# Forgetting attention: the second round's maxima of the first half of tokens are taken before the second half of tokens is prepared

**Trace summary.** One profiled execution on the slowest core, in us unless ns is written; L12 is line 12 of the kernel. 1 busy time (PEld: TensorE's weight loads), 2 busy tenths in 40 slices (PEclk: granted clock), 3 DMA queues, 4 the chain that ended last, 5 costly groups with the idle time before them and its releaser, 6 DMA issues.

```text
span 916.1 us, 11549 instructions; the slowest of 8 cores (909.2 to 916.1 us)
## 1 busy us (share of the span) xinstructions
PE 804.0 (88%) x3968; PEld 413.3 (45%) x3996; DVE 566.3 (62%) x1705; ACT 326.1 (36%) x670; POOL 299.2 (33%) x232
## 2 busy tenths in 40 slices
PE   6889888787978989989999998886889979999876
PEld 3456456565655434444433333343334334434343
DVE  1776599998986673752442356576888442532466
ACT  2343624343330111013243362353455662423223
POOL 0002477777664670841000500200000013434320
PEclk9999899999999999999999999998999998999989
DMA  8201500000000600004000041133003000000200
GB/s 239 70 1 30 172 0 2 1 1 1 2 1 1 197 1 1 0 1 119 1 1 0 5 81 28 27 73 59 1 29 129 1 2 0 1 0 1 84 7 7
DMA packets 16628, 31.56 MB, mean 34 GB/s; under 512 B 4926, under 2 KB 13486, under 8 KB 15150
## 3 DMA queue, kind: packets, MB, share of 16 engines
q1 hardware_dynamic: 15802, 30.72, 12.4%
q0 software_dynamic: 768, 0.10, 0.1%
HBM read 28.91 MB, written 1.70 MB: 33 GB/s over the span
## 4 chain that ended last, share of the span: by engine, by line
PE 58%; DVE 23%; issue 8%; POOL 4%; ACT 4%; DMA 2%; POOLq 0%; DVEq 0%; SPq 0%; ACTq 0%
PE banks L1511 7%; PE banks L1526 5%; DVE work L937 5%; PE banks L2310 4%; DVE late_weights L2151 4%; PE banks L2354 3%; PE banks L2311 3%; PE banks L1947 3%; PE banks L1925 3%; PE banks L1906 2%; PE banks L633 2%; PE banks L647 2%; PE banks L1389 2%; PE banks L1158 2%; PE banks L1122 2%
## 5 line engine op out<-in xcount | busy, mean ns | idle before, releaser
L1029 POOL TENSOR_TENSOR work<-work 128x1024 f32<-128x1024 f32 x62 | 120.0, 1966 | 51.4 <-DVE work L1003 42.6
L2151 DVE TENSOR_REDUCE late_weights<-banks 128x1 f32<-128x512 f32 (+3 forms) x192 | 95.1, 550 | 19.6 <-PE banks L1908 14.5
L1973 ACT ACTIVATE work<-banks 128x1024 f32<-128x1024 f32 (+3 forms) x96 | 73.7, 809 | 63.1 <-PE banks L1927 47.6
L937 DVE SCALAR_TENSOR_TENSOR work<-banks,work 128x1024 f32<-128x1024 f32 x64 | 76.6, 1214 | 16.8 <-PE banks L713 8.9
L1577 ACT ACTIVATE work<-banks,expert_weights 128x512 f32<-128x512 f32 x68 | 46.3, 685 | 92.4 <-PE banks L1511 92.3
L1511 PE MATMUL banks<-xT,expert_weights 128*128 128x512 f32 x136 | 75.3, 638 | 0.7 <-ACT work L1577 0.7
L647 PE MATMUL banks<-constants,work 128*128 128x128 f32 x512 | 72.6, 289 | 3.7 <-DVE expert_weights L951 3.6
L243 POOL TENSOR_TENSOR rstd<-variance_eps,constants 128x4 f32<-128x4 f32 (+1 forms) x17 | 16.9, 997 | 178.0 <-DVE variance_eps L227 178.0
L647 PEld LDWEIGHTS banks<-constants,work 128*128 128x128 f32 x512 | 64.2, 150 | 19.8 <-issue 9.7
L2275 POOL DMA_DIRECT2D work<-late_weights x24 | 12.6, 532 | 182.7 <-DVE late_weights L2148 160.1
L713 PE MATMUL banks<-work 128*128 128x512 bf16 x112 | 37.8, 411 | 31.1 <-DVE work L937 28.6
(11 more groups left out here) (348 smaller groups left out, 1540.8 us busy)
## 6 DMA issues: line engine op xcount, KB each, us to landing
expert_weights<-in_e_w SPq DMA_DIRECT2D x2, 2176.0 KB
late_weights<-in_t_tw SPq DMA_DIRECT2D x1, 2048.0 KB, 9.9
work<-split_q SPq DMA_DIRECT2D x32, 64.0 KB
expert_weights<-in_t_tw SPq DMA_DIRECT2D x1, 2048.0 KB, 7.6
work<-split_k SPq DMA_DIRECT2D x8, 192.0 KB
expert_weights<-in_e_wg SPq DMA_DIRECT2D x1, 1152.0 KB, 6.3
expert_weights<-in_e_wu SPq DMA_DIRECT2D x1, 1152.0 KB, 8.6
expert_weights<-in_e_wd SPq DMA_DIRECT2D x1, 1152.0 KB, 10.9
```

What stands on the lines that cost most here:

```text
L937: dve.scalar_tensor_tensor(out=weights, in0=net.pairs[(2, 0)[h % 2]][:, :], scalar=8.0, in1=weights, op0=ALU.is_gt, op1=ALU.mult).then_inc ...
L1029: return engine.tensor_tensor(out=e, in0=bc(fx[:, h, :], 2, PKEYS), in1=bc(ed[:, PH + h, :], 1, PKEYS), op=ALU.mult)
L1973: act.activation(self.e[:, n % 2, 2 * pair:2 * pair + 2, lo:GW], net.pairs[2 + pair][:, :].rearrange("p (q t) -> p q t", q=2)[:, :, lo:GW] ...
L2151: dve.reduce_max(self.m[:, r, 2 * it + half, h:h + 1], bank[:, 0:width], AX.X).then_inc(net["f_unit_read"], 1)
```

**Old kernel.**

| | us |
|---|---|
| time, median of 3 runs (lowest, highest) | 920.47 (919.51, 920.82) |
| the profiled execution's own time | 917.87 |
| span of its slowest core | 916.1 |
| PE busy in the span | 804.0 (88%) |
| DVE busy in the span | 566.3 (62%) |
| ACT busy in the span | 326.1 (36%) |

**Computes.**

```python
q = (x @ Wq).reshape(b, n, h, hd).transpose(0, 2, 1, 3)
k = (x @ Wk).reshape(b, n, h, hd).transpose(0, 2, 1, 3)
v = (x @ Wv).reshape(b, n, h, hd).transpose(0, 2, 1, 3)
log_f = jax.nn.log_sigmoid(x @ Wf).transpose(0, 2, 1)
c = jnp.cumsum(log_f, axis=-1)
scores = jnp.einsum('bhid,bhjd->bhij', q, k) * scale
scores = scores + c[..., :, None] - c[..., None, :]
scores = jnp.where(causal, scores, NEG)
attn = jax.nn.softmax(scores, axis=-1)
out = jnp.einsum('bhij,bhjd->bhid', attn, v)
return out.transpose(0, 2, 1, 3).reshape(b, n, d) @ Wo
```

**Modification.** The 20 units of the third block and its turn (units 34 to 53) move from steps 5 and 6 to steps 2 to 4, in banks of their own ring, and the second half's projection waits for them instead of for the first 34. The preparation moves one to two steps later. The fourth block's turn comes at its end and not three units after it, so that it is unit 67. By step 8 67 units are due and not 64; from step 14 on the plan is as before.

```diff
--- before.py
+++ after.py
@@ -1643,11 +1643,13 @@
     BLOCKS, STEPS = 8, 48
     DECAY, MAXIMA, ROWS = 64, 96, P
 
-    LEAD, DELAY = 34, 3
-    DUE = ((4, 34), (6, 54), (8, 64), (10, 78), (14, 104), (21, 137), (28, 170), (35, 199), (36, 200))
+    LEAD, AHEAD = 34, 54
+    DELAYS = {1: 0, 3: 0}
+    DELAY = 3
+    DUE = ((1, 34), (4, 54), (6, 54), (8, 67), (9, 68), (14, 104), (21, 137), (28, 170), (35, 199), (36, 200))
     SCALES = (float(FD) ** -0.5, 1.0)
 
-    LEAD_BANKS, RING_BANKS, PV_BANK, LAST_BANK = (2, 3, 0), (1, 0, 3), 2, 3
+    LEAD_BANKS, AHEAD_BANKS, RING_BANKS, PV_BANK, LAST_BANK = (2, 3, 0), (3, 0, 1), (1, 0, 3), 2, 3
     PREP_BANKS = ({"q": 0, "k": 2, "z": 3, "v": 0}, {"q": 3, "k": 0, "z": 1, "v": 3})
     QK_CASTS, CASTS, RESTS = 6, 9, 6
     STACK_DMAS = {(0, 0): 16, (0, 1): 14, (1, 0): 16, (1, 1): 14}
@@ -1658,9 +1660,9 @@
     GELU_ACT = {12: ("cast0", "abs"), 14: ("cast1", "softplus"), 16: ("cast2", "f0"), 18: ("f1",), 20: ("f2",)}
     GELU_DVE = {13: ("rest0",), 15: ("rest1", "scan"), 17: ("sub0", "values"), 19: ("sub1",)}
     GELU_UNITS = {**{c: (2, 2) for c in range(24, 32)}, 32: (1, 0), 33: (0, 1)}
-    MAIN_PE = {1: ("forth",), 2: ("project",), 4: ("values",)}
-    MAIN_ACT = {1: ("xT",), 3: ("cast0", "abs"), 4: ("cast1", "softplus"), 5: ("cast2", "f0"), 6: ("f1",), 7: ("f2",)}
-    MAIN_DVE = {3: ("rest0",), 4: ("values",), 5: ("rest1", "scan"), 6: ("sub0",), 7: ("sub1",)}
+    MAIN_PE = {1: ("forth",), 4: ("project",), 5: ("values",)}
+    MAIN_ACT = {1: ("xT",), 4: ("cast0", "abs"), 5: ("cast1", "softplus"), 6: ("cast2", "f0"), 7: ("f1",), 8: ("f2",)}
+    MAIN_DVE = {4: ("rest0",), 5: ("rest1", "scan", "values"), 6: ("sub0",), 7: ("sub1",)}
 
     def __init__(self, net):
         self.net = net
@@ -1720,7 +1722,7 @@
             plan.append(row)
             for b in range(self.BLOCKS):
                 end = max(k for k, x in enumerate(rows) if x[0] == b)
-                if i == min(end + (0 if b == 1 else self.DELAY), len(rows) - 1):
+                if i == min(end + self.DELAYS.get(b, self.DELAY), len(rows) - 1):
                     turns.append(len(plan))
                     plan.append((b, None, None, None))
         return plan, turns
@@ -1790,7 +1792,7 @@
             pe.wait_ge(net["w4_loaded"], 16 * 6)
             net.group_start(pe, 4, g)
             if g:
-                pe.wait_ge(net["f_unit_read"], self.LEAD)
+                pe.wait_ge(net["f_unit_read"], self.AHEAD)
             pe.matmul(net.bank[banks["q"]], self.wq, xg, start=True, stop=True).then_inc(net["f_qk"], 1)
             pe.matmul(net.bank[banks["k"]], self.wk, xg, start=True, stop=True).then_inc(net["f_qk"], 1)
             pe.matmul(net.bank[banks["z"]][0:16, :], self.wf, xg, start=True, stop=True).then_inc(net["f_z"], 1)
@@ -1853,11 +1855,11 @@
             if self.slot_ended(n):
                 uses.append(("slot", self.slot(n - 2)))
         uses.append(("slot", self.slot(self.STEPS - 1)))
-        banks, last, turn = {}, {}, 0
+        banks, last, turn, second = {}, {}, 0, False
         for use in uses:
-            ring = self.LEAD_BANKS if use[0] == "unit" and use[1] < self.LEAD else self.RING_BANKS
-            if use == ("unit", self.LEAD):
-                last, turn = {}, 0
+            if not second and (use[0] == "slot" or use[1] == self.AHEAD):
+                last, turn, second = {}, 0, True
+            ring = self.RING_BANKS if second else self.AHEAD_BANKS if use[1] >= self.LEAD else self.LEAD_BANKS
             bank = ring[turn % len(ring)]
             if ("unit", len(self.plan) - 1) in banks:
                 bank = self.LAST_BANK
@@ -1872,8 +1874,10 @@
         bank, before = self.banks[use]
         if before is not None:
             pe.wait_ge(net["f_unit_read" if before[0] == "unit" else "f_normed"], before[1] + 1)
-        elif use[0] == "unit":
-            g = use[1] >= self.LEAD
+        elif use[0] == "unit" and self.LEAD <= use[1] < self.AHEAD:
+            net.group_start(pe, 4, 1)
+        else:
+            g = use[0] == "slot" or use[1] >= self.AHEAD
             if bank == self.PREP_BANKS[g]["v"]:
                 pe.wait_ge(net["f_v_copied"], g + 1)
             if bank == self.PREP_BANKS[g]["k"]:
```

**Predicted.** The prediction took VectorE to bound the layer between 592 and 634 us. About 10 us of its idle time removed, less 4.5 and 2.5 us, gave 3 us gained: 917.4 us, between 913.0 and 920.9.

**After the run.** New time over old: 1.0058, so slower.

| | before | changed |
|---|---|---|
| median of the executions, us | 919.14 | 921.88 |
| ratio, 95% interval | | 1.0058 [1.0039, 1.0077] |
| span of the slowest core in the profiled execution, us | 916.1 | 920.2 |

What follows compares the result with a forecast made beforehand.

Steps and rivals of the forecast that it cites:

- the sum: Between 592 and 634 us: about 10 us of VectorE idle removed, less 4.5 and 2.5 us given back, 3 us gained.
- Step 8's wait of 5.5 us for the third block's maxima goes away: At step 8, maxima sent long before remove TensorE's 5.5 us DMA wait and about 1 us of slow restart.
- About 3.5 us of VectorE's first gap of 6.58 us is filled: From 594 to 600.52 us, the third block's units in steps 2 to 4 fill about 3.5 of 6.6 us.
- 4.5 us without work around the projection: Projection waits for the last of the 20 units; VectorE then has nothing until the first rest, 4.5 us lost.
- 2.5 us of gaps in the chain of casts and sums: Steps 5 and 6, without units: casts, scan and sums hand over between ScalarE and VectorE, 2.5 us of gaps.
- Net 3 us gained: Over the whole change: 10 - 4.5 - 2.5 = 3 us gained.
- The late stack as the way to slower: Decay rows 5 us later hold the fifth block's first unit; gain and 2 us more lost, 922.5 us; slower: chance 0.16.
- Everything from step 14 on is the same, so the shift reaches the end: From step 14 on: order unchanged, both engines eight or nine tenths busy in slices 29 to 31, so the shift should last.

**Why the prediction was wrong.**

**The main cause** is two new waits of TensorE for stacked rows that are not yet in place, about equal in weight; the sum had neither. The larger: the second half is prepared behind the third block's 20 units, so its projection starts 21.3 us after the layer's start where it started 8.2, and its first parts (bfloat16 pieces of its queries and keys) leave for DRAM 10.7 us later on average and 12.9 on the slowest core. From there to the whole round-0 stack in place (queries, keys and decay rows of the second half) are some 23 to 25 us of transport (613.46 to 636.52 us on the slowest core). In the kernel before there were 31.6 us from the first parts to the fifth block's first unit, which needs that stack, and the last rows were issued 20.3 us behind the first parts:

```profile
600.51 0.60 SPq L2218 DMA_DIRECT2D split_q<-expert_weights  x1
...
620.80 2.94 SPq L2255 DMA_DIRECT2D work<-work  x3
...
632.11 0.38 PE L1906 MATMUL banks<-work 96*128 96x512 bf16 x1
```

Now the unit comes due before the stack is in place and waits at the head of TensorE's queue: 2.4 us on the slowest core of one profile of the changed kernel, 4.0 us on that of the other, 2.0 to 3.2 us on two or three more cores, and 0.5 us or nothing on the rest. With that stack filled from the first half's parts, which are ready early, and all else as in the changed kernel, the ratio to the kernel before fell from 1.0057 to 1.0024 and the slowest core by 3.9 us, from 921.0 to 917.1. That this is the wait, and not also the transfers taken out of a busy stretch, was not separated.

**The second wait.** The third block's first unit was moved to step 2 without a look at its own inputs, the stack of round 1, which is sent only from the layer's start: 1.6 to 3.1 us of waiting on every core. With one transfer in front of it replaced by a memset the wait fell from 2.3 to 1.2 us on average, the slowest core by 2.9 us, and the ratio was 1.0026; with that and the early stack it was 0.9997 [0.9978, 1.0016]. So the loss goes when the first wait is gone and the second shorter; the lower granted clock that follows them was not taken away by itself.

**Step by step:**

- *Step 8's wait of 5.5 us for the third block's maxima goes away.* Right: no such wait is left, and the maxima are sent 8.5 us earlier on average.
- *About 3.5 us of VectorE's first gap of 6.58 us is filled.* Too large: on the slowest core nothing was filled. The gap was still 4.26 us, and behind it came 0.56, 1.58, 0.31 and 0.42 us more, 7.1 us in all, while TensorE worked there at a granted clock of 0.54 after 2.8 us of waiting for round 1's stack. The sum put that wait at nothing.
- *4.5 us without work around the projection.* 2.86 us: right in kind, less in size.
- *2.5 us of gaps in the chain of casts and sums.* 0.77 + 0.33 + 1.24 + 0.46 = 2.8 us, right.
- *Net 3 us gained.* By VectorE's idle time (mean of the cores, from the layer's start to the fourth block's send) it was 17.2 us before and 15.3 after: 1.9. By the fifth block's send it was 18.0 and 17.9: nothing.
- *The late stack as the way to slower, 922.5 us, with a chance of 0.16.* Here is the failed step: the sum, 10 - 4.5 - 2.5, put TensorE's wait for the second half's stack at nothing and left it to a rival, and measured it is 2 to 4 us on three or four of the eight cores, the slowest among them. It could have been dated from the trace before: of the 31.6 us between the first parts and the unit some 13 go as the preparation moves back, and the last rows alone were issued 20.3 us behind the first parts. The rival had the place right and the reason in part: the decay rows came not 5 but 9.5 us later (last cast at 629.6 and not 620.1), but with these rows issued 2.5 us sooner behind the first parts the wait did not shorten. That its 922.5 us lies near the measured 921.88 is luck: it meant 2 us over the 920.47 of three early executions, where the loss measured side by side is 0.58%, some 5 us.
- *Everything from step 14 on is the same, so the shift reaches the end.* Only for the order of the work. The stretch between the fifth and the sixth block's sends takes 24.0 us on every core of the kernel before, and 25.5 to 25.7 on four of the eight cores of the changed one, where the lower granted clock cost 3.1 to 3.4 us of full speed between 652 and 668 us (0 to 1.7 before). The longer one is also there on seven cores of the kernel before with only the fourth block's turn moved, which has no wait for a stack. What decides between the two was not tried.
- *One core's sum was taken for a time that is a maximum over eight.* The mean core lost 3.5 us, the slowest 5.9, as a wait that hits some cores for 2 to 4 us and spares others spreads them: the standard deviation across cores was 2.5 us before and 3.6 to 3.8 after, and 2.3 with the stack early.

**The fourth block's turn**, moved to the block's end, is neither shown to be the cause nor cleared. Moved alone in the kernel before, it gave 1.0014 [0.9983, 1.0045], which is not clear of 1, but its mean core was 2.8 us longer, which is, and in its profile the layer ended 3.7 us later on average, with TensorE waiting 2.3 to 2.6 us for the split of the maxima in front of the turn. Put back inside the changed kernel, it left the slowest core as it was (921.1 us against 921.0) and made the mean core 2.7 us longer, as the turn then stood behind the units that wait for the stack; put back with the stack early, it gave 1.0048 instead of 1.0024, as the fourth block's maxima came late for step 12. What the early turn costs inside the changed kernel is thus open.

**Open:** why removing one wait and shortening the other gives only parity when the fifth block is then sent 3.4 us earlier. Part of that lead goes in the next stretch (25.2 us where before had 24.0), behind the low clock; the early turn may hold another part; for the rest there is one profile only.

**What to carry to other kernels.**

When work is pulled ahead into an idle gap, date two things from the old trace before counting the gain: when the inputs of the pulled work land, and when the results of whatever it pushes back are next needed at the head of an in-order queue, transport included. Here the block pulled ahead found its own stack 1.6 to 3.1 us short, and the preparation, pushed back by 13 us, had a transport of over 20 us behind it and a consumer that hardly moved. And where the metric is the slowest of eight cores, a wait near the edge, which some cores meet and others do not, costs more than its mean.

**What the runs showed of the hardware.**

- The stack's transport took long: from 610 to 640 us on the slowest core the queues moved 2.65 MB in 3,035 packets, all but two under 2 KB, 88 GB/s, with the 16 engines' share at 0.49. Bringing forward the issue of the last 24 KB (three transfers of decay rows) by 2.5 us did not bring their landing forward (24.8 us behind the first send and not 23.1, one core of each kernel).
- A short wait of TensorE can cost more than itself. Around and after 2.8 us without work the granted clock was 0.60 and then 0.54 of full speed in the two stretches of 4 us from 596 on, that is, mostly at the lower of its two levels (1.2 of 2.4 GHz); on core 6, after a wait of 1.6 us, it stayed at 1.00 up to 616. The projection's first two passes over 512 columns took 2.04 us on three cores of the changed kernel, where the granted clock was low, and 1.10 on the others. The Trainium skill, TensorE: Matmul & The Clock Gate, "What's actually happening", has the low rate as the default that activity lifts; the trace agrees.
- The same order of work gives two lengths of one stretch, 24.0 or about 25.6 us, on different cores of one execution, and the longer one goes with a longer time at the low clock (3.1 to 3.4 us of full speed lost against 0 to 0.5 in the changed kernel).
